# Three outputs of the token product from five products of mixed inputs and mixed weights

**Trace summary.** The page is one execution under the profiler, slowest core; times in us unless marked ns, Lnnn a source line. Parts: engine busy times, 40 slices in busy tenths (PEclk is TensorE's granted clock), DMA queues, the critical chain, the costliest instruction groups (busy, mean ns, idle before and its releaser), DMA issues.

```text
span 634.0 us, 10961 instructions
## 1 busy us (share of the span) xinstructions
PE 616.9 (97%) x4288; PEld 611.0 (96%) x4288; DVE 477.3 (75%) x1072; ACT 435.0 (69%) x639; POOL 145.5 (23%) x147
## 2 busy tenths in 40 slices
PE   9999899999999999999999999999999999999885
PEld 9898799999999999999999999999999999999785
DVE  5875876787858778785877868587786868778774
ACT  5687765949678494866849586694958769495843
POOL 5313213031131302213030221304013130400230
PEclk9998899999999999999999999999999999999989
DMA  8300001001010000101001010100101010000001
GB/s 326 121 2 1 1 0 31 20 1 50 2 49 1 26 23 2 49 1 46 4 9 41 1 50 1 42 8 4 47 1 48 2 39 11 2 25 1 24 1 48
DMA packets 9608, 18.39 MB, mean 29 GB/s; under 512 B 582, under 2 KB 6486, under 8 KB 9174
## 3 DMA queue, kind: packets, MB, share of 16 engines
q1 hardware_dynamic: 9270, 17.43, 8.5%
q10 hardware_dynamic: 288, 0.28, 0.3%
HBM read 11.67 MB, written 6.05 MB: 28 GB/s over the span
## 4 chain that ended last, share of the span: by engine, by line
PE 82%; issue 7%; DVE 5%; ACT 3%; POOL 1%; DMA 1%; DVEq 0%; POOLq 0%; ACTq 0%
PE ps L976 79%; PE ps L1034 3%; DVE uc L729 1%; POOL rstd L315 1%; DMA par<-params 1%; DVE sp L639 0%; DVE state L767 0%; DVE sums L708 0%; POOL sums L350 0%; ACT sums L417 0%; ACT decay L493 0%; ACT w_sign L411 0%; DVE state L774 0%; POOL sums L328 0%; ACT u_h L466 0%
## 5 line engine op out<-in xcount | busy, mean ns | idle before, releaser
L976 PE MATMUL ps<-u_h,wg_h 128*128 128x370 f32 x288 | 96.0, 333 | 1.0 <-DVE u_l L749 1.0
L976 PE MATMUL ps<-u_h,wg_l 128*128 128x370 f32 x288 | 95.4, 331 | 0.0
L976 PE MATMUL ps<-u_l,wg_h 128*128 128x370 f32 x288 | 95.1, 330 | 0.0
L976 PE MATMUL ps<-xb_h,w_sign 128*128 128x370 f32 x256 | 87.6, 342 | 2.5 <-DVE xb_l L760 2.4
L976 PE MATMUL ps<-w_sign,g_l 128*123 128x256 f32 x384 | 88.9, 281 | 0.0
L976 PE MATMUL ps<-w_sign,g_h 128*123 128x256 f32 x384 | 88.9, 281 | 0.0
L315 POOL TENSOR_TENSOR rstd<-var_eps,mhalf 123x3 f32<-123x3 f32 (+2 forms) x46 | 35.9, 780 | 226.0 <-DVE var_eps L700 226.0
L976 PE MATMUL ps<-xb_l,w_sign 128*128 128x370 f32 x256 | 86.0, 336 | 0.0
L729 DVE SCALAR_TENSOR_TENSOR uc<-ps,par,uc 128x368 f32<-128x368 f32 (+2 forms) x144 | 76.9, 591 | 2.0 <-ACT uc L451 1.6
L976 PE MATMUL ps<-tok_wh,x_h 128*123 128x256 f32 x270 | 76.5, 288 | 0.0
L513 ACT ACTIVATE g<-ps,par,alpha 128x369 f32<-128x369 f32 x128 | 74.3, 668 | 2.3 <-PE ps L976 2.1
(11 more groups left out here) (131 smaller groups left out, 1571.0 us busy)
## 6 DMA issues: line engine op xcount, KB each, us to landing
x_raw<-xT SPq DMA_DIRECT2D x16, 375.0 KB, 9.2
out<-sums SPq DMA_DIRECT2D x15, 369.0 KB
g<-wgT SPq DMA_DIRECT2D x1, 1152.0 KB, 10.6
sums<-w1T SPq DMA_DIRECT2D x1, 1024.0 KB, 5.7
g<-w2T SPq DMA_DIRECT2D x1, 1024.0 KB, 5.0
sums<-wtokT SPq DMA_DIRECT2D x2, 384.0 KB, 6.0
uc<-wiT SPq DMA_DIRECT2D x1, 768.0 KB, 8.3
sums<-woT SPq DMA_DIRECT2D x1, 384.0 KB, 7.2
```

Of the source, the lines that this page charges most:

```text
L976: ins = pe.matmul(acc, a, b, start=(first and k == 0), stop=(last and k == len(pairs) - 1))
```

**Old kernel.**

| what | value |
|---|---|
| median of 3 runs | 634.33 us (634.22 to 636.63) |
| the profiled execution, time / span | 636.16 us / 634.0 us |
| TensorE busy | 616.9 us, 97% |
| VectorE busy | 477.3 us, 75% |
| ScalarE busy | 435.0 us, 69% |
| GpSimd busy | 145.5 us, 23% |
| mean granted TensorE clock | 0.99 |
| chain that ended last | TensorE 82%, issue 7%, VectorE 5%, ScalarE 3% |

**Computes.**

```python
# x (16, 375, 256), offsets (0, 3, 6), 369 outputs in time
x = concatenate([x[:, o:o + 369] for o in (0, 3, 6)], axis=-1)
h = einsum('btd,od->bto', x, W) + b                       # the token product
gi = layernorm(h) @ Wi.T ; gate, u = split(gi)
u = causal depthwise conv, 4 taps (u) + conv_b
forget, inp = split(u @ Wg.T + bg)
alpha = exp(-8 softplus(base) sigmoid(forget))
s[t] = alpha[t] * s[t-1] + sqrt(1 - alpha[t]**2 + 1e-6) * sigmoid(inp[t]) * u[t]
h = h + (gelu(gate) * s) @ Wo.T
h = h + gelu(layernorm(h) @ binarized(w1).T + b1) @ binarized(w2).T + b2
```

**Change tried.** For sequences 3 to 15 the three tiles become the residue classes of the rows (rows are put in groups of three, and the input, the transposes and the output are reordered for it), so that the three outputs are a short convolution of five delayed inputs with three weights. Five products of mixed inputs (v) and mixed weights (gw) are made instead of nine, and the outputs are put together from them. GpSimd takes five differences of the input, VectorE combines them, ScalarE and GpSimd make the high and low parts; the weights are mixed once in steps 0 and 1. Sequences 0 to 2 keep the nine direct products. Room for the new tiles comes from shared memory: the gated output lies in the tiles of u, the token weights in those of g, one tile xn serves both norms. The order of the stages on TensorE stays.

```diff
+NQ, NR = 41, 3
+X_AT = (0, NR * (NQ + 1), 2 * NR * (NQ + 1))
+DIRECT = 3
+Y_TERMS = (4, 3, 1, 0, 2)
...
-        tok_wh, tok_wl = sb("tok_wh", [P, NJ, DIM], F32R), sb("tok_wl", [P, NJ, DIM], F32R)
+        gw_h, gw_l = sb("gw_h", [P, 5, KX, DIM], F32R), sb("gw_l", [P, 5, KX, DIM], F32R)
...
+        v = sb("v", [P, 5, KX, TT])
+        v_h, v_l = sb("v_h", [P, 5, KX, TT], F32R), sb("v_l", [P, 5, KX, TT], F32R)
...
-        y_h, y_l = sb("y_h", [P, KH, T], F32R), sb("y_l", [P, KH, T], F32R)
...
+        y0_h, y0_l = (a[:, NJ * DIM:NJ * DIM + KH * T] for a in (flat_gh, flat_gl))
+        flat_uh, flat_ul = (a[:, :, :].rearrange("p a b -> p (a b)")[:, 0:KH * T] for a in (u_h, u_l))
...
+        def delayed(a, k, d):
+
+            at0 = X_AT[d % NR] + NR * (d // NR)
+            return a[:, k, at0:at0 + TT]
+
+        def delays(a, d):
+
+            at0 = X_AT[d % NR] + NR * (d // NR)
+            return a[:, :, at0:at0 + TT]
...
+            def x_differences(n, p):
+
+                pool.wait_ge(in_x[p], 8 * (n - p) + 16)
+                pool.wait_ge(taps, 9 * (n - 1) + 1)
+                x = x_raw[:, p]
+                pool.tensor_tensor(v[:, 1], delays(x, 3), delays(x, 1), ALU.subtract).then_inc(x_diff, 1)
+                pool.tensor_tensor(v[:, 2], delays(x, 4), delays(x, 2), ALU.subtract).then_inc(x_diff, 1)
+                pool.tensor_tensor(v[:, 0], delays(x, 2), delays(x, 0), ALU.subtract).then_inc(x_diff, 1)
+                pool.tensor_tensor(v[:, 3], delays(x, 2), delays(x, 1), ALU.subtract).then_inc(x_diff, 1)
+                pool.tensor_tensor(v[:, 4], delays(x, 3), delays(x, 2), ALU.subtract).then_inc(x_diff, 1)
...
+            def terms_low(n):
+
+                pool.wait_ge(x_hi, n + 1)
+                pool.tensor_tensor(v_l[:, :, :, :].rearrange("p j k t -> p (j k t)"),
+                                   v[:, :, :, :].rearrange("p j k t -> p (j k t)"),
+                                   raw(v_h[:, :, :, :]).rearrange("p j k t -> p (j k t)"),
+                                   ALU.subtract).then_inc(x_split, 1)
...
+            def tok_sums():
+
+                pool.wait_ge(alpha_sum, 2)
+                pool.wait_ge(scanned, 3)
+                pool.tensor_tensor(tok_r0, raw(flat_gh[:, 0:KX * DIM]), raw(flat_gl[:, 0:KX * DIM]),
+                                   ALU.add).then_inc(tok_whole, 1)
+                pool.tensor_tensor(tok_r12, raw(flat_gh[:, KX * DIM:3 * KX * DIM]),
+                                   raw(flat_gl[:, KX * DIM:3 * KX * DIM]), ALU.add).then_inc(tok_whole, 1)
...
                     pool.wait_ge(xn2_ready, 3 * n + NT)
+                    if DIRECT <= n + 2 < NSEQ:
+                        terms_low(n + 2)
...
+                    tok_sums()
...
+            def terms_high(n):
+
+                act.wait_ge(x_terms, 3 * (n - DIRECT) + 3)
+                act.wait_ge(tok_done, tok_before(n))
+                act.activation(v_h[:, :, :, :].rearrange("p j k t -> p (j k t)"),
+                               v[:, :, :, :].rearrange("p j k t -> p (j k t)"), ACT.Copy).then_inc(x_hi, 1)
...
+            def outer_weights():
+
+                for j, (src, scale) in ((0, (0, 0.5)), (2, (2, 1.0))):
+                    cols = slice(src * KX * DIM, (src + 1) * KX * DIM)
+                    for dst, whole in ((gw_h, flat_gh), (gw_l, flat_gl)):
+                        act.activation(dst[:, j].rearrange("p k d -> p (k d)"), raw(whole[:, cols]), ACT.Copy,
+                                       scale=scale).then_inc(gw_hi, 1)
+
+            def inner_weights():
+
+                for k, (j, src, scale) in enumerate(((4, tok_sum, -0.5), (3, tok_r1, -1.0 / 6), (1, tok_mix, 1.0 / 6))):
+                    act.wait_ge(tok_mixed, (3, 5, 5)[k])
+                    act.activation(gw_h[:, j].rearrange("p k d -> p (k d)"), src, ACT.Copy,
+                                   scale=scale).then_inc(gw_hi, 1)
 
...
+                need(act, att_done, 3 * n if n > 1 else 0)
...
+                    if at(n, 2) and m == 0:
+                        act.wait_ge(gw_lo, 3)
...
+                outer_weights()
...
+                u_parts(i + 1)
+                if at(i, 1):
+                    inner_weights()
                 if exists(i + 2):
-                    x_part(i + 2, p)
-                u_parts(i + 1)
...
+            def tok_outputs(n, stage):
+
+                hn, pst = h[0:TT, n % NH], [ps[0:TT, b] for b in tok_banks(n)]
+                done, had = tok_before(n), 3 * DIRECT + 8 * (n - DIRECT)
+                m1, m2, m4 = pst[0][:, 0:DIM], pst[0][:, DIM:2 * DIM], pst[2][:, 0:DIM]
+                m3, m0 = pst[1][:, 0:DIM], pst[1][:, DIM:2 * DIM]
+
+                def out(k, t, ins):
+                    ins.then_inc(h_ready, 1)
+                    dve.wait_ge(h_ready, had + k)
+                    if t is not None:
+                        dve.bn_stats(stats[0][0:TT, t], hn[:, t]).then_inc(bn_ready[0], 1)
+
+                if stage == 0:
+                    dve.wait_ge(tok_done, done + 2)
+                    need(dve, outb_ready, n - NH + 1)
+                    out(1, None, dve.tensor_tensor(hn[:, 0], m1, row[0:TT, 0], ALU.add))
+                    dve.tensor_tensor(hn[:, 1], hn[:, 0], m2, ALU.subtract).then_inc(h_ready, 1)
+                    dve.tensor_tensor(hn[:, 2], hn[:, 0], m2, ALU.add).then_inc(h_ready, 1)
+                    dve.wait_ge(tok_done, done + 4)
+                    dve.wait_ge(h_ready, had + 3)
+                    out(4, 1, dve.scalar_tensor_tensor(out=hn[:, 1], in0=m3, scalar=2.0, in1=hn[:, 1],
+                                                       op0=ALU.mult, op1=ALU.add))
+                    out(5, None, dve.tensor_tensor(hn[:, 0], m0, hn[:, 2], ALU.add))
+                    out(6, 0, dve.tensor_tensor(hn[:, 0], m3, hn[:, 0], ALU.add))
+                else:
+                    dve.wait_ge(tok_done, done + 5)
+                    out(7, None, dve.tensor_tensor(hn[:, 2], m4, hn[:, 2], ALU.add))
+                    out(8, 2, dve.scalar_tensor_tensor(out=hn[:, 2], in0=m3, scalar=4.0, in1=hn[:, 2],
+                                                       op0=ALU.mult, op1=ALU.add))
+
+            def x_combine(n, p):
+
+                k = n - DIRECT
+                dve.wait_ge(x_diff, 5 * k + 5)
+                dve.scalar_tensor_tensor(out=v[:, 0:3:2], in0=v[:, 0:2], scalar=-2.0, in1=v[:, 1:3],
+                                         op0=ALU.mult, op1=ALU.add).then_inc(x_terms, 1)
+                dve.scalar_tensor_tensor(out=v[:, 3], in0=v[:, 3], scalar=-2.0, in1=v[:, 4],
+                                         op0=ALU.mult, op1=ALU.add).then_inc(x_terms, 1)
+                dve.wait_ge(x_terms, 3 * k + 2)
+                dve.scalar_tensor_tensor(out=v[:, 4], in0=delays(x_raw[:, p], 1), scalar=-2.0, in1=v[:, 4],
+                                         op0=ALU.mult, op1=ALU.add).then_inc(x_terms, 1)
+
+            def mix_weights():
+
+                dve.wait_ge(tok_whole, 2)
+                dve.wait_ge(xt_ready, 2)
+                dve.tensor_tensor(tok_sum, tok_r0, tok_r2, ALU.add).then_inc(tok_mixed, 1)
+                dve.scalar_tensor_tensor(out=tok_mix, in0=tok_r1, scalar=2.0, in1=tok_r0,
+                                         op0=ALU.mult, op1=ALU.add).then_inc(tok_mixed, 1)
+                dve.wait_ge(tok_mixed, 1)
+                dve.tensor_tensor(tok_sum, tok_sum, tok_r1, ALU.add).then_inc(tok_mixed, 1)
+                dve.wait_ge(tok_mixed, 2)
+                dve.scalar_tensor_tensor(out=tok_mix, in0=tok_r2, scalar=4.0, in1=tok_mix,
+                                         op0=ALU.mult, op1=ALU.add).then_inc(tok_mixed, 1)
+                dve.wait_ge(tok_mixed, 3)
+                dve.scalar_tensor_tensor(out=tok_r1, in0=tok_r1, scalar=-2.0, in1=tok_sum,
+                                         op0=ALU.mult, op1=ALU.add).then_inc(tok_mixed, 1)
+
+            def mixed_low():
+
+                for k, (j, src, scale) in enumerate(((4, tok_sum, -0.5), (3, tok_r1, -1.0 / 6), (1, tok_mix, 1.0 / 6))):
+                    dve.wait_ge(gw_hi, 4 + k + 1)
+                    dve.scalar_tensor_tensor(out=gw_l[:, j].rearrange("p k d -> p (k d)"), in0=src, scalar=scale,
+                                             in1=raw(gw_h[:, j]).rearrange("p k d -> p (k d)"),
+                                             op0=ALU.mult, op1=ALU.subtract).then_inc(gw_lo, 1)
...
-                    add_tok(i + 1, 1 - p, (0, 1))
+                    tok_outputs(i + 1, 0)
                     moments(i + 1, 0, slice(0, 2))
-                    add_tok(i + 1, 1 - p, (2,))
+                    tok_outputs(i + 1, 1)
...
                 u_low(i + 1)
+                if at(i, 1):
+                    mix_weights()
+                if exists(i + 2):
+                    x_combine(i + 2, p)
                 add_att(i, p)
-                norm(i, p, 1, xn2, xn2_ready, t2_done)
+                if at(i, 1):
+                    mixed_low()
...
```

(144 more changed lines are left out.)

13 lines of the change are left out of this document (7 added, 6 removed).

**Forecast.** The prediction took TensorE, 97% busy, as the bound, with a VectorE serial loop of almost the step's period close behind; 634.3 + 3 for the steps + 5 for mixing the weights gave 642 us, range 632 to 650.

**Effect.** The edit cost 4.1% of the run time.

The changed kernel takes 661.0 us (660.13 to 661.69), beside 634.96 us for the kernel before in the same runs: ratio 1.0406, 95% interval 1.0379 to 1.0432, so 26 us slower. The profiled execution took 660.13 us, with a span of 658.3 us, 24.3 us more than before. The mean granted clock was 0.985, before it was 0.99.

A forecast was written before the change was run, and what follows sets the result against it.

The forecast's parts named there:

- the saved matmuls are worth nothing at the end: TensorE's token product: 24 matmuls fewer free 2.9 us a step, which become waits ahead of xn transposes and wi product.
- VectorE's token outputs: VectorE's serial loop: 1.65 us of waits go, five operations of about 2.1 us come, xn some 0.4 us later.
- a step costs 0.1 to 0.3 us more, about 3 us over 13: Serial loop through VectorE: later xn uses up the gate product's slack of 0.2 to 0.3 us, lengthening each step.
- the mixing of the weights, 5 us: Once: five VectorE operations and three low parts ahead of sequence 1's norm, sequence 2's tanh waiting, estimated 5 us.
- The way that was named for the other side: New operations overlap better, VectorE's loop shortens 1 us a step: 13 us off, 5 back, 626 us; chance of faster 0.15.

**Why the prediction was right in its direction and wrong in its size.**

**What decided.** The kernel became 26 us slower because one serial loop sets the step and the change put work into it: gate product, its last tanh, then VectorE's list from the input term through token outputs, norm, scan, low parts and convolution to the low part of u, and the next gate product. A turn of that loop took 37.2 us before, as long as TensorE's own work in a step. The change took 2.9 us from TensorE and added 1.3 us to the loop, in each step, and 8.8 us once in steps 1 and 2. The most direct number: with the GpSimd work moved in time, the gated output written in order and the mixing of weights left out, the kernel took 638.81 us instead of 661.0, beside 634.2 us for the kernel before, with the five products and all their matmuls in place. The forecast was 642 us, 3 us for the steps and 5 us for the mixing of the weights; both terms were too small.

**Right: the saved matmuls are worth nothing at the end.** The prediction said that 2.9 us a step would turn into waits of TensorE ahead of the xn transposes and of the product with wi. The changed kernel shows 13.4 and 11.4 us of them, where both were under 3 us together, and a third that was not foreseen, 6.4 us for the last token output. With twelve extra matmuls a step, half of the saving, put back into TensorE's list behind the token product, the time stayed at 661.01 us.

**Right: VectorE's token outputs.** Five more operations for two lost waits were to make xn 0.4 us later. VectorE's stretch from the low part of xb to the end of the xn norm went from 7.07 to 7.39 us. With the other costs of the change undone the step stayed 0.2 us over that of the kernel before, within the 0.1 to 0.3 us that were forecast from this alone.

**Wrong: "a step costs 0.1 to 0.3 us more, about 3 us over 13".** It was 1.30 us, 15.7 us over the twelve steps up to step 14; what comes after that got no longer. The term counted only what is new in VectorE's list and took every other operation at its length of before. Four old operations did not keep it:

- The input term takes 1.75 us instead of 1.31, and the second low part of g 1.39 us instead of 0.91. Both read two operands in SBUF, and both now start while a GpSimd operation on SBUF is running, as a new low part of v pushed the residual adds back, and the five new differences began just ahead of that low part of g. With GpSimd's work held back until each of the two was done, they had their old lengths again, a step was 0.85 us shorter and the time fell from 661.0 to 651.52 us.
- The high and low parts of the gated output are now written row class by row class: ScalarE's copy takes 1.41 us instead of 1.13, VectorE's subtraction 1.39 us instead of 1.31, one behind the other. With both going through the state in order they went back to 1.13 and 1.31 us, and the time fell from 661.0 to 656.85 us.

For the first of these the Trainium skill, page "SBUF — State Buffer", section "SBUF: two separate sides", has the rule: VectorE and GpSimd share one port pair as an exclusive lock, a VectorE operation with two SBUF inputs takes it against a GpSimd operation that reads SBUF, and the one that starts first blocks the other for a whole instruction. The trace agrees: 0.45 and 0.48 us of standing still on VectorE's side, and a difference of inputs at 1.40 us instead of 0.72 on GpSimd's. The convolution, one operand of which is in PSUM, kept its 3.12 us beside the same differences.

**Mis-sized: the mixing of the weights, 5 us.** It cost 8.25 us: with the mixing left out the kernel took 652.75 us instead of 661.0. The operations on VectorE were seen; not seen was that the norm of sequence 0, in step 1, would take 4.02 us instead of 1.06 beside GpSimd's two sums, again VectorE and GpSimd at SBUF at once. These 3.0 us are about what the forecast of 5 us lacked.

The way that was named for the other side, a loop that shortens by 1 us a step, did not occur; it lengthened by 1.3 us.

**What to carry to other kernels.**

Where two engines have nearly the same period, work taken from one is worth nothing until the other's loop is shortened, and the slack there bounds what a change may add. Before moving work to GpSimd, look at which VectorE operations with their operands in SBUF stand in the serial loop, and start the GpSimd work behind them: here two semaphore waits together were worth 0.85 us a step. When a layout changes, price every operation that reads or writes it, not only the one for which it was changed.

**What the runs showed of the hardware.**

- VectorE stood still for the length of whole GpSimd instructions: three norm operations of 256 columns took 4.02 us beside GpSimd sums of 1.26 and 2.39 us, 1.06 us without them. They have one tile operand in SBUF each, not two. The Trainium skill, page "SBUF — State Buffer", section "Who interferes with whom", states that a tensor_scalar too can enter a mode that uses both ports, and then contends with GpSimd; the 4.02 us agree with it.
- A ScalarE copy of 128x1107 elements from float32 to float32r took 1.13 us in order and 1.41 us when it went through groups of three elements; the same reordering cost VectorE's subtraction of that size 0.08 us.
